# A second set of PSUM banks for the edge walk of a graph network, and scans and turns at the head of a slot

### What is the reference?

```python
for _ in range(6):                                  # third layer
    agg = segment_sum(x[row], col, num_segments=n)
    message = relu((agg / deg) @ W_h_weight.T + W_h_bias)
    x = x + message
...
h = gcn_conv(x, edge_index, W1, b1, n)              # fourth layer; adds b1, scales by the degrees
h = tanh(h)
return h @ W2 + b2
```

### What was edited?

Before, an iteration is turned, multiplied and read in the two banks `PH`, and the pairs have four banks `XB` and two `PC`. Now even iterations use `PH` and odd ones two more banks (`HB`), and the pairs have two banks `XB`; the pair's output rows are summed in `PC`, where its products were, and the end of the last walk's iterations in `XB`. The first iteration of a slot (but for a walk's first) is turned ahead of the pair's turn and scanned ahead of the pair's addition and statistics; its first affine half comes ahead of the pair's reciprocal. The second iteration is turned ahead of the late pair's rows in the six walks. ScalarE normalises a pair before it starts on the next pair's `z`.

```diff
-    XB = [[ps(ctx, f"l_XB{r}{b}") for b in range(2)] for r in range(2)]
-    PC = [ps(ctx, f"l_PC{b}") for b in range(2)]
+    XB, PC = ([ps(ctx, f"l_{n}{b}") for b in range(2)] for n in ("XB", "PC"))
+
+    HB = [PH, [ps(ctx, f"l_PH{b}") for b in range(2)]]
...
             def turn(j):
...
-                    if is_d(j - 2):
-                        pe.wait_ge(o_set, 2 * (j - 2 - D0) + b + 1)
+                    if is_d(j - 1):
+                        pe.wait_ge(x3_set, 2 * (j - 1 - D0) + b + 1)
...
             def rows(j):
...
-                    pc_user[b] = (tanh_set, n + 1)
-                    nc.tensor.matmul(XB[j % 2][b][:, :], ones3[:, :], split_out[:, :], start=True, stop=False)
+                    pc_user[b] = (o_set, n + 1)
+                    nc.tensor.matmul(PC[b][:, :], ones3[:, :], split_out[:, :], start=True, stop=False)
...
             def hop_turn(i):
...
-                    pe.wait_ge(*((wk_z, n - 1) if i else ph_user[b]))
+                    if i < 2:
+                        pe.wait_ge(*(ph_user[b], (normed2[b], no2(D0 - 1, b) + 1))[i])
+                    else:
+                        pe.wait_ge(wk_z, n - 3)
                     for k in range(nt):
-                        last = nc.tensor.transpose(PH[b][:, k * P:(k + 1) * P], got[:, k, :], ident[:, :])
+                        last = nc.tensor.transpose(HB[i % 2][b][:, k * P:(k + 1) * P], got[:, k, :], ident[:, :])
...
             for place, sl in enumerate(slots):
                 j, its = sl.pair, sl.its
+                opens = its and its[0] % IT == 0
+                if its and not opens:
+                    hop_turn(its[0])
                 if j is not None:
                     turn(j)
                 if j is not None and MIX < j <= D0:
                     x3(j - 1)
-                for i in its[:1]:
-                    hop_turn(i)
+                if opens:
+                    hop_turn(its[0])
                 if late is not None:
                     turn2(late)
                     prod(late)
                 for i in its[:1]:
                     hop_prod(i)
+                for i in its[1:]:
+                    if i < F0:
+                        hop_turn(i)
                 if late is not None:
                     rows(late)
                 for i in its:
                     if i >= F0 + 2:
                         end_prod(i - F0 - 2)
                 for i in its[1:]:
-                    hop_turn(i)
+                    if i >= F0:
+                        hop_turn(i)
...
                 if j is not None:
+                    norm1(j)
                     z(j + 1)
-                    norm1(j)
...
                     end_rstd(IT - 1)
+                opens = its and its[0] % IT == 0
+                if its and not opens:
+                    if last_hop:
+                        messages(its[0])
+                    sums(its[0])
                 if j is not None:
                     x2(j)
                     if MIX < j <= D0:
                         stats2(j - 1)
-                if last_hop:
-                    messages(its[0])
+                if opens:
+                    if last_hop:
+                        messages(its[0])
+                    sums(its[0])
                 for i in its[:1]:
-                    sums(i)
+                    if i < F0:
+                        affine(i, 0)
                 if j is not None:
                     ln1.dve_rstd(dve, j)
...
                     if i < F0:
-                        for b in range(2):
-                            affine(i, b)
+                        affine(i, 1)
                         update(i)
```

More of the change, by code:

```diff
@@ L1681, in turned_in, with summed_in @@
     def turned_in(j, b):
-        return XB[j % 2][b] if is_d(j) else (PC, PH)[j % 2][b]
+        return XB[b] if is_d(j) else (PC, PH)[j % 2][b]
+    def summed_in(j, b):
+        return XB[b] if is_d(j) else (HB[1], XB)[j % 2][b]
+    assert D0 % 2
     ln1 = Norm(ctx, "l_ln1", lambda j: (width(j, 0), width(j, 1)), on_act="all")
@@ L1880, in _ @@
             pc_user = [(x2_set, 2 * (D0 - 1 - (D0 - 1) % 2) + b + 1) for b in range(2)]
+            xb_user = [None, None]
             ph_user = [(x2_set, 2 * (D0 - 2 + (D0 - 1) % 2) + b + 1) for b in range(2)]
@@ L1895, in turn @@
                     last.then_inc(turned, 1)
+                    if is_d(j):
+                        xb_user[b] = (x2_set, q + 1)
             def x3(j):
@@ L1901, in x3 @@
                         pe.wait_ge(ln1.normed, 2 * j + b + 1)
-                        if not is_d(j) and full(j - 2, b):
+                        if is_d(j):
+                            pe.wait_ge(*xb_user[b])
+                            xb_user[b] = (x3_set, 2 * (j - D0) + b + 1)
+                        elif full(j - 2, b):
                             pe.wait_ge(normed2[b], no2(j - 2, b) + 1)
-                        nc.tensor.matmul(XB[r][b][:, :], ones3[:, :], split_r6[:, :], start=True, stop=False)
+                        nc.tensor.matmul(summed_in(j, b)[:, :], ones3[:, :], split_r6[:, :], start=True, stop=False)
                         if not is_d(j):
-                            nc.tensor.matmul(XB[r][b][:, :], ident[:, :], X2[r][b][:, :, :].rearrange("p t d -> p (t d)"), start=False, stop=False)
-                        nc.tensor.matmul(XB[r][b][:, :], ident[:, :], NR[r][b][:, :, :].rearrange("p t d -> p (t d)"), start=False,
+                            nc.tensor.matmul(summed_in(j, b)[:, :], ident[:, :], X2[r][b][:, :, :].rearrange("p t d -> p (t d)"), start=False, stop=False)
+                        nc.tensor.matmul(summed_in(j, b)[:, :], ident[:, :], NR[r][b][:, :, :].rearrange("p t d -> p (t d)"), start=False,
                                          stop=True).then_inc(x3_sum, 1)
@@ L1927, in rows @@
                     pe.wait_ge(tanh_set, n + 1)
-                    pc_user[b] = (tanh_set, n + 1)
-                    nc.tensor.matmul(XB[j % 2][b][:, :], ones3[:, :], split_out[:, :], start=True, stop=False)
+                    pc_user[b] = (o_set, n + 1)
+                    nc.tensor.matmul(PC[b][:, :], ones3[:, :], split_out[:, :], start=True, stop=False)
                     for k in range(4):
-                        last = nc.tensor.matmul(XB[j % 2][b][:, k * P:(k + 1) * P], HT[b][:, k, :], w32[:, :], start=False, stop=(k == 3))
+                        last = nc.tensor.matmul(PC[b][:, k * P:(k + 1) * P], HT[b][:, k, :], w32[:, :], start=False, stop=(k == 3))
                     last.then_inc(p2_set, 1)
@@ L1955, in hop_prod @@
                             pe.wait_ge(blocks_in, 16 * N_BLOCKS)
-                        nc.tensor.matmul(PH[b][:, 0:nt * P], LH[0:rows, h * P:(h + 1) * P], VB[0:rows, w, 0:nt * P], start=True, stop=False)
+                        nc.tensor.matmul(HB[i % 2][b][:, 0:nt * P], LH[0:rows, h * P:(h + 1) * P], VB[0:rows, w, 0:nt * P], start=True, stop=False)
                         for k in range(nt):
-                            last = nc.tensor.matmul(PH[b][:, k * P:(k + 1) * P], T[b][:, k * P:(k + 1) * P], wht[:, :], start=False, stop=(k == nt - 1))
+                            last = nc.tensor.matmul(HB[i % 2][b][:, k * P:(k + 1) * P], T[b][:, k * P:(k + 1) * P], wht[:, :], start=False, stop=(k == nt - 1))
                     else:
-                        last = nc.tensor.matmul(PH[b][:, 0:nt * P], w31[:, :], T[b][:, 0:nt * P], start=True, stop=True)
+                        last = nc.tensor.matmul(HB[i % 2][b][:, 0:nt * P], w31[:, :], T[b][:, 0:nt * P], start=True, stop=True)
                     last.then_inc(wk_prod, 1)
@@ L1966, in end_prod @@
                     pe.wait_ge(f_th, n + 1)
-                    pe.wait_ge(*pc_user[b])
-                    pc_user[b] = (f_o, n + 1)
-                    nc.tensor.matmul(PC[b][:, 0:nt * P], ones3[:, :], split_out[:, 0:nt * P], start=True, stop=False)
+                    pe.wait_ge(*xb_user[b])
+                    xb_user[b] = (f_o, n + 1)
+                    nc.tensor.matmul(XB[b][:, 0:nt * P], ones3[:, :], split_out[:, 0:nt * P], start=True, stop=False)
                     for k in range(nt):
-                        last = nc.tensor.matmul(PC[b][:, k * P:(k + 1) * P], ZR[i % 2][b][:, k, :], w32[:, :], start=False, stop=(k == nt - 1))
+                        last = nc.tensor.matmul(XB[b][:, k * P:(k + 1) * P], ZR[i % 2][b][:, k, :], w32[:, :], start=False, stop=(k == nt - 1))
                     last.then_inc(f_prod, 1)
@@ L2033, in norm2 @@
                         c = 4 * b + k
-                        rows = X2[j % 2][b][:, k, :] if is_d(j) else XB[j % 2][b][:, k * D:(k + 1) * D]
+                        rows = X2[j % 2][b][:, k, :] if is_d(j) else summed_in(j, b)[:, k * D:(k + 1) * D]
                         if full(j, b):
@@ L2136, in stats2 @@
                         nc.vector.tensor_tensor(X2[j % 2][b][:, :, :], X2[j % 2][b][:, :, :],
```

(14 more changed lines are left out.)

### What did one profiled run look like?

The page is one execution under the profiler, slowest core; times in us unless marked ns, Lnnn a source line. Parts: engine busy times, 40 slices in busy tenths (PEclk is TensorE's granted clock), DMA queues, the critical chain, the costliest instruction groups (busy, mean ns, idle before and its releaser), DMA issues. The chain is left out here.

```text
span 3832.5 us, 45814 instructions
## 1 busy us (share of the span) xinstructions
PE 2688.4 (70%) x11055; PEld 1629.9 (43%) x11055; DVE 2151.4 (56%) x7980; ACT 2008.4 (52%) x4381; POOL 1429.8 (37%) x1507
## 2 busy tenths in 40 slices
PE   4666545556666667899999557787877878775741
PEld 2343324444444545454544222354544545443420
DVE  5533345556668856333333454686776777776620
ACT  1555445556456665455555565566556566563400
POOL 6445344433434245000000000546464645444476
PEclk8877777778888788999999656898888888876865
DMA  4544433434445555334334565444444545433210
GB/s 85 147 134 123 117 102 95 122 94 133 127 127 177 166 155 166 116 133 138 134 137 135 169 213 198 154 149 145 142 144 141 156 137 153 124 100 103 78 60 37
DMA packets 528965, 504.90 MB, mean 132 GB/s; under 512 B 58706, under 2 KB 389955, under 8 KB 528616
## 3 DMA queue, kind: packets, MB, share of 16 engines
q1 hardware_dynamic: 477388, 415.73, 33.9%
q0 software_dynamic: 47184, 85.73, 8.6%
q10 hardware_dynamic: 4172, 0.99, 0.1%
HBM read 246.45 MB, written 260.27 MB: 132 GB/s over the span
## 5 line engine op out<-in xcount | busy, mean ns | idle before, releaser
L1839 POOL DMA_INDIRECT h_G<-step_tab,row_i x294 | 281.2, 957 | 526.5 <-DMA step_tab<-l_NR 250.9
L796 PE MATMUL a_PA<-a_H,w 128*128 128x512 f32 x504 | 307.7, 743 | 192.0 <-ACT a_H L960 153.4
L1839 POOL DMA_INDIRECT h_M<-step_tab,row_i x294 | 283.9, 966 | 222.3 <-PE h_P L1944 143.5
L1559 DVE TENSOR_SCALAR b_Y<-b_BP,col 128x512 f32<-128x512 f32 x148 | 109.9, 743 | 354.1 <-PE b_BP L1513 354.1
L208 ACT ACTIVATE l_ln_sd<-l_ln_mv,lneps 128x8 f32<-128x8 f32 (+1 forms) x136 | 41.0, 302 | 464.5 <-DVE l_ln_mv L2148 299.8
L1513 PE MATMUL b_BP<-b_Z,w 128*128 128x512 f32 x592 | 266.3, 592 | 0.0
L270 POOL DMA_INDIRECT h_G<-msg_tab,row_i x147 | 141.1, 960 | 318.6 <-PE h_P L306 148.9
L1541 ACT ACTIVATE b_Z<-b_BQ,bn 128x512 f32<-128x512 f32 x148 | 115.0, 777 | 256.7 <-PE b_BQ L1505 256.4
L2184 DVE TENSOR_TENSOR_SCAN h_T<-keep,h_T,h_P 128x512 f32<-128x512 bf16 x196 | 223.2, 1139 | 30.6 <-remote 17.1
L796 PEld LDWEIGHTS a_PA<-a_H,w 128*128 128x128 f32 x504 | 105.8, 235 | 315.8 <-ACT a_H L960 180.9
L969 ACT ACTIVATE a_H<-a_PA,col 128x512 f32<-128x512 f32 x252 | 163.5, 669 | 135.0 <-PE a_PA L796 85.1
(11 more groups left out here) (384 smaller groups left out, 6730.6 us busy)
## 6 DMA issues: line engine op xcount, KB each, us to landing
b_HI<-hin_tab SPq DMA_DIRECT2D x148, 256.0 KB, 2.8
y_tab<-b_Y SPq DMA_DIRECT2D x148, 256.0 KB, 2.0
l_Y<-y_tab SPq DMA_DIRECT2D x148, 256.0 KB
l_X<-x_tab SPq DMA_DIRECT2D x148, 256.0 KB
x_tab<-a_X SPq DMA_DIRECT2D x112, 256.0 KB
hin_tab<-a_HI SPq DMA_DIRECT2D x112, 256.0 KB
a_XR<-in_x SPq DMA_DIRECT2D x97, 256.0 KB
out_rows<-l_O SPq DMA_DIRECT2D x97, 256.0 KB
```

What stands on the lines that cost most here:

```text
L796: nc.tensor.matmul(PA[b][:, 0:nt * P], w[:, :], h[b][:, 0:nt, :].rearrange("p t d -> p (t d)"), start=True, stop=True).then_inc(done, 1)
L1559: nc.vector.tensor_scalar(Y[b][:, :], BP[b][:, :], col[:, C_B12:C_B12 + 1], None, ALU.add).then_inc(b_y, 1)
L1839: pool.indirect_dma_start(out=GR_[i % 2][b][:, k, :], out_offset=None, in_=table[:, :], in_offset=bass.IndirectOffsetOnAxis(ap=row_i[:, t ...
```

### How fast was the old version?

| | before |
|---|---|
| time, median of 3 runs | 3826.21 us (3822.8 to 3834.8) |
| the profiled execution's own time | 3834.24 us |
| its span | 3832.5 us |
| TensorE matmul busy | 2688.4 us (70%) |
| VectorE busy | 2151.4 us (56%) |
| ScalarE busy | 2008.4 us (52%) |
| GpSimd busy | 1429.8 us (37%) |
| mean granted TensorE clock | 0.816 of full speed |

### Did it help?

Run time went up by 1.5%.

The changed kernel took 3885.69 us (median of 10 runs, 3871.12 to 3904.5), the kernel before 3829.97 us (10 runs): a ratio of 1.0149, 95% interval 1.0124 to 1.0173, which is 57 us slower by that ratio (the medians differ by 55.7 us).

A forecast was written before the change was run, and what follows sets the result against it. It took the 21.4 us slots with a pair as bound by the late pair's product preceding the iteration's on TensorE; 0 to 21 us lost, 7 to 21 us saved and perhaps steadier supply summed to about -5 us: 3821 us, range 3770 to 3860.

The forecast's parts named there:

- the sum: Over the walks' slots, 0 to 21 us lost with pairs against 7 to 21 us saved without: about -5 us, 3821 us.
- The mechanism named for the walks: In walk slots with a pair, TensorE keeps the late pair's product ahead of the iteration's, so VectorE's 2.53 us wait stays.
- the rival of a larger gain: The 2.53 us wait comes from bank or scan; half of it saved in 42 slots gives about 3773 us.
- GpSimd off the path: GpSimd's 177.3 us of waits for turns shrink without gain: 14 gathers make 17.5 us, less than the 21.4 us slot.
- The delayed rows: Late pair's rows and first normalisation come later; VectorE may wait 0 to 0.5 us more in some 42 slots, 0 to 21 us.
- The slower outcome that was named: Delayed rows and normalisation push the second scan and sum by 1 us in each of 42 slots, ending near 3865 us.
- Slots without a pair: TensorE waits 4.45 us for the scan there; turning early may save 1 to 3 us in each of seven, 7 to 21 us.

### Why was the prediction wrong?

The prediction was 3821 us with 3770 to 3860; the kernel took 3885.69 us, about 57 us more than before.

- **The main cause: two swapped calls on ScalarE.** The change also makes ScalarE normalise a pair before it computes the next pair's `z` (the batch norm's scale, bias and relu on rows just loaded). The main loop has a long stage ahead of the walks, 25 slots with a pair and no iteration, and this order holds there too. With it, `z`, its turn, the addition and the statistics of the next pair can't run beside this pair's normalisation: a slot with one layer norm went from 6.16 to 9.81 us, one with two from 13.65 to 14.67 us, and the stage from 252.6 to 311.7 us. With these two calls put back and all else of the change kept, the kernel took 3825.63 us, a ratio of 1.000 (0.998 to 1.002) to the kernel before; with them alone swapped in the kernel before, it took 3886.97 us; with the old order in those 25 slots alone the changed kernel took 3830.74 us.
- **The step that failed** is the sum. It counted slots of the walks only (some 42 with pairs, seven without) and so gave this move no cost outside them. It had no term for the order on ScalarE in the walks either: the 0 to 0.5 us a slot that it allowed were for VectorE's order, late rows and a normalisation held back by the affine step. The wait that the sum left out was in the trace before: TensorE idled 3.4 to 4.4 us in 24 of the 25 slots for ScalarE's `z`. In the slots with one layer norm, what went ahead of `z` lengthened the slot by its own duration (3.18 us, and the wait of 0.47 us for its factors: 3.65 us); in those with two, by 1.02 us only.
- **The mechanism named for the walks held.** The prediction said that VectorE's wait ahead of the affine step comes from the late pair's product in TensorE's order and would stay, with the scan earlier or not. It stayed for the most part: 2.53 us in a slot before, 2.31 us after, 122 us and 103 us over six walks. With the iteration's product moved ahead of the late pair's, and ScalarE's old order ahead of the walks, these waits fell from 98 to 17 us; so the rival of a larger gain, that the bank or the scan causes them, falls. That the time then rose from 3830.74 to 3923.18 us is a second lesson: the late pair's chain, not the iteration's, closes the loop.
- **GpSimd off the path: right.** The prediction said that its waits shrink without a gain. Its waits for turned rows in the six walks fell from 179.6 us (133.6 + 46.0) to 108.6 us (66.1 + 42.5); with the waits for which the profile names no releaser, from 203.9 to 171.0 us, so the fall is 33 to 71 us. With the two calls on ScalarE put back, where GpSimd's waits are short too, the kernel was still no faster than before.
- **The delayed rows: right in size.** VectorE's waits for the late pair's rows went from 38.8 to 53.1 us over six walks (56.0 us with one wait for which the profile names no releaser), 14 to 17 us of the 0 to 21 us allowed for. Set against them, its waits ahead of the affine step fell by 20 us (122.2 to 102.5). The slower outcome that was named, a full 1 us in each of 42 slots of the walks and about 3865 us, is not what came: the six walks were 11.6 us shorter.
- **Slots without a pair: too hopeful.** A saving of 1 to 3 us in each was expected. At the end of the sixth walk four iterations, which make two slots, took 44.2 us before and 42.6 us after from scan to scan, so 0.8 us a slot; TensorE still waited about 5 us for the scan.
- **The sum for the walks** was -5 us. The kernel with ScalarE's old order shows 0 (interval -9 to +8 us, from its ratio). A saving of about 5 us can be neither shown nor excluded; single profiles have the six walks at 1049.7 to 1050.5 us with the second set of banks (and TensorE's products in the order of the change), and at 1057.0 and 1062.1 us without it.

Why a swapped pair of calls acts like this: with `z` behind the normalisation in ScalarE's program, `z` began at 2162.72 us, as the normalisation ended, 3.86 us after the square root began; with `z` ahead it began after 0.21 us. Neither call needs the other's result, so this is the order of the program alone. The Trainium skill states such an order in "Perfetto Trace Analysis", section "Tensor Engine Instruction (MATMUL, LD_WEIGHTS)": "ACT/DVE/GPSIMD are strict FIFO". The traces agree, by these two delays.

### What carries over to other kernels?

When a change reorders one engine's loop body, look at every kind of iteration that runs this body, not only at the one for which it was made: here the loss lay in slots without any walk in them, and one condition on the slot's kind would have kept it out. Where the next iteration's chain closes the loop, as it did in these slots, put first in an engine's program what starts that chain on the other engines, and behind it what only ends this iteration's. And a wait can be removed at one place and come back at two others, if what was pushed back is on the loop too: name the chain that closes the loop before changing which of two products goes first.

### What else the runs showed

With the iteration's product ahead of the late pair's, it got slower as well as earlier: in one such slot its eight matmuls took 2.07 us, against 1.16 us in the slot of the kernel before. Granted clock and busy time around it in that run (stretch, its length, busy us and instructions of each engine, then the granted clock):

```profile
2855.00:2858.40 3.40, 0.13 (x2) 0.00 (x0) 3.37 (x7) 2.81 (x8) 2.00 (x3) 0.98 0.27 77
2858.40:2863.10 4.70, 4.64 (x18) 3.66 (x19) 4.44 (x20) 0.49 (x2) 3.75 (x4) 0.50 0.93 256
```

TensorE had been idle for 3.33 us ahead of the product, and it ran at a granted clock of 0.50, the 1.2 GHz level of 2.4 GHz. So a wait of TensorE can cost more than its own length. But here that price mostly changed hands. Between 2500 and 3400 us the matmuls of the first iteration's product took 421 ns (median) in this run and 275 ns without the edit, while those of the late pair's product, now behind it, took 593 ns instead of 1057 ns. In both runs the slow matmuls are those that come soon after TensorE's wait in the slot (over six walks, 117.2 us ahead of the late pair's turn without the edit, 144.3 us ahead of the first iteration's product with it). The granted clock of that stretch was 0.86 without the edit and 0.85 with it.
